# Moving a weight load, a bank cycle and a buffer order inside an attention and FFN kernel

**Profile.** One profiled execution on the slowest core, in us unless ns is written; L12 is line 12 of the kernel. 1 busy time (PEld: TensorE's weight loads), 2 busy tenths in 40 slices (PEclk: granted clock), 3 DMA queues, 4 the chain that ended last, 5 costly groups with the idle time before them and its releaser, 6 DMA issues.

```text
span 7908.2 us, 107940 instructions; the slowest of 8 cores (7878.9 to 7908.2 us)
## 1 busy us (share of the span) xinstructions
PE 6770.0 (86%) x43624; PEld 3400.0 (43%) x43624; DVE 993.7 (13%) x2180; ACT 2004.6 (25%) x2296; POOL 558.0 (7%) x1192
## 2 busy tenths in 40 slices
PE   7999987569999897667999888777699998977777
PEld 3444433324444344433444334554344443455553
DVE  1000002230000011122000001111300001010002
ACT  2111011211120014521121012664121200056660
POOL 0000001100000001100000000000000000000000
PEclk9999998789999998888999999888899999989998
DMA  4554342153444441034344443101543444410005
GB/s 93 78 76 70 69 83 46 37 156 69 75 75 72 77 76 28 23 97 111 75 77 76 67 86 59 25 17 40 151 75 75 77 66 81 81 28 23 23 12 128
DMA packets 240203, 544.23 MB, mean 69 GB/s; under 512 B 103841, under 2 KB 112161, under 8 KB 232033
## 3 DMA queue, kind: packets, MB, share of 16 engines
q0 software_dynamic: 93392, 377.58, 28.1%
q1 hardware_dynamic: 127890, 126.18, 5.4%
q10 hardware_dynamic: 18432, 33.56, 1.7%
HBM read 864.31 MB, written 50.33 MB: 116 GB/s over the span
## 4 chain that ended last, share of the span: by engine, by line
PE 62%; ACT 13%; DMA 10%; DVE 7%; issue 4%; POOL 2%; ACTq 1%; DVEq 0%; SPq 0%; POOLq 0%
PE pball L419 31%; PE pball L473 15%; ACT a2p L732 11%; PE pball L644 3%; PE pball L765 3%; PE pball L582 3%; PE pball L557 3%; DVE a2p L812 2%; DMA x<-x 2%; DMA out<-x 2%; DMA ar<-wq 2%; POOL a2p L741 2%; PE pball L716 2%; DMA ar<-wk 1%; PE pball L876 1%
## 5 line engine op out<-in xcount | busy, mean ns | idle before, releaser
L419 PE MATMUL pball<-ar 128*128 128x512 bf16 x11264 | 2441.0, 380 | 5.2 <-DVE ar L295 5.2
L419 PEld LDWEIGHTS pball<-ar 128*128 128x128 bf16 x11264 | 1103.9, 98 | 1340.8 <-issue 17.4
L732 ACT ACTIVATE a2p<-pball,sc_tok 128x1024 bf16<-128x1024 f32 (+3 forms) x1152 | 1201.7, 1043 | 1337.0 <-PE pball L716 638.2
L473 PE MATMUL pball<-ar 128*128 128x512 bf16 x5632 | 1266.0, 386 | 89.3 <-DVE scrA L487 83.1
L765 PE MATMUL pball<-ar,a2p 128*128 128x128 bf16 x8448 | 912.3, 225 | 203.8 <-DVE ar L837 104.9
L765 PEld LDWEIGHTS pball<-ar,a2p 128*128 128x128 bf16 x8448 | 782.1, 104 | 399.3 <-issue 314.5
L716 PE MATMUL pball<-ar 128*128 128x512 bf16 x2304 | 746.2, 413 | 182.7 <-ACT a2p L732 177.1
L473 PEld LDWEIGHTS pball<-ar 128*128 128x128 bf16 x5632 | 556.1, 99 | 798.5 <-issue 162.7
L772 PE MATMUL pball<-ones_col,a2p 128*128 128x1 bf16 x8448 | 846.5, 171 | 0.0
L772 PEld LDWEIGHTS pball<-ones_col,a2p 128*128 128x128 bf16 x8448 | 735.2, 98 | 120.1 <-issue 32.8
L430 ACT ACTIVATE a2p<-pball,gsc_s 128x512 bf16<-128x512 f32 x352 | 241.9, 687 | 1866.3 <-PE pball L419 1839.5
(11 more groups left out here) (92 smaller groups left out, 2276.8 us busy)
## 6 DMA issues: line engine op xcount, KB each, us to landing
ar<-gw POOLq DMA_DIRECT2D x176, 512.0 KB, 6.2
ar<-uw POOLq DMA_DIRECT2D x176, 512.0 KB, 8.2
ar<-dw POOLq DMA_DIRECT2D x176, 512.0 KB, 5.1
ar<-wq POOLq DMA_DIRECT2D x64, 512.0 KB, 5.1
x<-x ACTq DMA_DIRECT2D x128, 256.0 KB, 3.6
ar<-wc POOLq DMA_DIRECT2D x16, 2048.0 KB, 15.6
out<-x SPq DMA_DIRECT2D x128, 256.0 KB, 3.2
x_buf<-x SPq DMA_DIRECT2D x16, 1024.0 KB, 6.3
```

The costliest lines, as they stand in the source:

```text
L419: b.op("tensor", lambda e, half=half, cg=cg, ts=ts, bank=bank, slot=slot: e.matmul(pb[bank][:, 0:512], gu_sl(slot, half, cg), xnT_sl(cg, t ...
L473: b.op("tensor", lambda e, ic=ic, tc=tc, slot=slot: e.matmul(pb[tc][:, 0:512], hdn_sl(ic, tc * 128, 128), dn_sl(slot, ic % 4), start=(ic = ...
L732: b.op("scalar", lambda e, src=src, dst=dst, j=j, jh=jh: e.activation(dst, src, AF.Square, scale=sc_tok[:, j * 8 + jh:j * 8 + jh + 1]), ma ...
```

**Timings so far.**

| | before |
|---|---|
| median of 3 runs | 8466.15 us |
| the 3 runs | 7914.85, 8562.7, 8466.15 us |
| profiled execution, its own time | 7909.61 us |
| span of the slowest core in it | 7908.2 us (cores 7878.9 to 7908.2) |
| TensorE busy | 6770.0 us, 86% |
| ScalarE busy | 2004.6 us, 25% |
| VectorE busy | 993.7 us, 13% |
| mean granted TensorE clock | 0.927 of full speed |

**Reference program.**

```python
# x: (8, 4096, 2048); H=8 key heads, R=2, D=128, INTER=5632
def attn(xn):
    q = (xn @ Wq).reshape(B, T, H * R, D)
    k = (xn @ Wk).reshape(B, T, H, D)
    v = (xn @ Wv).reshape(B, T, H, D)
    log_g = log_sigmoid(6.906768 + xn @ Wg)          # (B, T, H)
    logG = cumsum(log_g, axis=1)                     # repeated for R
    a = (q k^T / sqrt(D)) ** 2 * exp(logG[t] - logG[s])   # causal, else 0
    y = (a @ v) / (sum(a) + 1e-6)
    return y.reshape(B, T, H * R * D) @ Wc + bc
def ffn(xn):
    return ((silu(xn @ gate_w.T * gate_s) * (xn @ up_w.T * up_s)) @ down_w.T) * down_s
xn = layernorm(x)
out = x + attn(xn) * silu(ffn(xn))
```

**Modification.** The load of Wv in one piece (16 slices of 1024 columns, in f32 8 MB) is gone from its place. Four loads of a quarter each are issued instead, behind the issues of the slices 1, 3, 5 and 7 of Wk. The sixteen transposes write to four PSUM banks in turn (2, 3, 0, 1) instead of two. Head 0 of the attention takes K and V slot 0 instead of slot 1, and the K load of every head waits for the last Q matmul; before, the K loads to slot 1 waited for the last down matmul only.

```diff
-                    b.dma("gpsimd", g_wv, wv_st, wv_d, waits=[(tm, s3_done)])
-                    wv_rdy = (g_wv, g_wv.n)
...
                         wslice = (g_wq[slot], g_wq[slot].n)
+                        if kd % 2 == 1:
+                            q4 = (kd - 1) // 2
+                            b.dma("gpsimd", g_wv, wv_st[:, q4 * 4:q4 * 4 + 4, :],
+                                  wv_d[:, q4 * 4:q4 * 4 + 4, :],
+                                  waits=[(tm, s3_done)])
...
+                    wv_rdy = (g_wv, g_wv.n)
                     for tc in range(NTC2):
...
+                    tp_cyc = [2, 3, 0, 1]
                     for jl in range(NTC2):
...
-                        bk = 2 + (jl % 2)
+                        bk = tp_cyc[(2 * jl) % 4]
...
-                        bko = 2 + (jl % 2 == 0)
+                        bko = tp_cyc[(2 * jl + 1) % 4]
...
-                        slot = (jh + 1) % 2
-                        kb_early = slot == 1 and NT * 128 >= 4096
+                        slot = jh % 2
                         b.dma("sync", s_kb[slot], kb_sl(slot, 0, SCH * 128),
                               ksc_d[jh, :, 0:SCH * 128],
-                              waits=[kb_free[slot],
-                                     (tm, s3_done) if kb_early else (tm, s5_done),
+                              waits=[kb_free[slot], (tm, s5_done),
                                      (s_ke[0], s_ke[0].n), (s_ke[1], s_ke[1].n)])
```

**Forecast.** The prediction took TensorE to bound the stages around the change. Its terms, -92 + 12 - 9 + 8 = -81 us, took the median of 8466 us to 8385 us, with a range of 7800 to 8500 us.

**Effect.** Run time went down by 0.78%.

The change gains a little under 1%: the ratio to the kernel before is 0.9922, with a 95% interval of 0.9898 to 0.9946. On the 7913 us that the kernel before takes in its shorter executions this is 62 us less (43 to 81).

A forecast was written before the change was run, and what follows sets the result against it.

The forecast's parts named there:

- a stall of 92 us: Start of the K projection: TensorE's wait for the first Wk slice behind Wv, 92 us over four blocks, goes almost wholly.
- 12 us given back in the K projection: K projection: a Wv quarter plus a Wk slice is tight beside two K products, costing 3 us a block, 12 in all.
- -9 and +8 us at the start of the attention: Before the first attention matmul: transposes' bank waits shrink by at best 9 us; head 0's later K/V loads cost 8 us.
- The other side: K projection and attention start: quarters delay slices 106 us, head 0's loads cost 40 us; 8520 us. Slower by over 2%: 3%.

**Why the prediction was right.**

**The main cause.** Before the change the first slice of Wk was issued behind the whole 8 MB of Wv on the same queue, and TensorE stood still at the start of the K projection for about 21 us in each of the four blocks (18 to 26 us, cores 4 to 7). Issuing that slice first removes the stall: the time from the gate projection to the first K matmul fell from 113.3 to 28.2 us over the four blocks. With that move alone it fell to the same 28.2 us; with everything but that move it stayed at 112.2 us. The mean span of a core, over the executions at the higher granted clock, fell by 70 us with the whole change, by 66 us with that move alone, and by 9 us with the rest alone.

**The sum.** The forecast was -81 us, 1%, from a stall of 92 us, 12 us given back in the K projection, and -9 and +8 us at the start of the attention. On 8466 us this is a ratio of 0.9904; measured was 0.9922 (0.9898 to 0.9946). As a mean of cores 4 to 7 the terms were -85.1, +16.6 and -3.4 us, together -72. The forecast stall was 7 us too large, the part given back 5 us too small, and the start of the attention 2 us better than forecast. The mechanism of each was right. The predicted median of 8385 us is no test of it: the median of all runs moved from 8383 to 8253 us, 130 us, and the stated range was 700 us wide.

**The stall** was read rightly, and so was the choice to count as the same stall a wait of 26.3 us that the profile put down to the gate polynomial on VectorE. The K matmul has no wait for that polynomial; on core 5 the gate stage fell by 91.0 us, which is 66.1 + 26.3 us to within 1.4 us. Had the label been taken at its word, 26 us, more than a quarter of the stall, would have been missing. The 92 us were core 5's; the mean of four cores is 85.1 us.

**The K projection** is the mis-sized term: +12 us were forecast and +16.6 us came. The forecast had its reason right, that a quarter with a slice on the queue too is tight beside two products, but its 3 us a block follow from no row, so that they came this near is in part luck. (A product is the 32 matmuls on one slice of Wk.) Worked out from the traces, as sums over the four blocks and means of cores 4 to 7, the stage is made of:

| | before | after | after, with no load of Wv |
|---|---|---|---|
| its matmuls back to back at full clock | 221.4 us | 221.4 us | 221.4 us |
| waits between them, up to the first V matmul | 5.5 us | 22.8 us | 8.0 us |
| matmuls made longer by a granted clock below 1 | 7.7 us | 6.1 us | 0.8 us |
| rest | 1.3 us | 2.2 us | 1.5 us |
| the stage | 235.9 us | 252.5 us | 231.7 us |

The first row is the V projection, which has as many matmuls of the same shape and took 221.4 us in each kernel. Some matmul records are missing, so the rows are good to about 1 us. Of the 16.6 us, 17.3 are waits. The clock, for which the forecast had no term, gave back 1.6 us only.

First the clock. In the third block of the kernel before, the windows (us, busy time of the engines, then granted clock, DMA share and GB/s) are the stall, a piece of it, the first K product behind it, and the second:

```profile
4630.00:4651.00 21.00, 0.52 (x3) 0.01 (x1) 3.43 (x5) 2.65 (x5) 0.00 (x0) 0.62 0.92 190
...
4638.00:4642.00 4.00, 0.00 (x0) 0.00 (x0) 0.00 (x0) 0.00 (x0) 0.00 (x0) 0.50 0.85 184
...
4651.00:4661.00 10.00, 9.52 (x35) 4.03 (x36) 8.17 (x16) 0.50 (x2) 0.00 (x0) 0.77 0.13 26
4661.00:4668.00 7.00, 7.00 (x34) 3.19 (x33) 2.36 (x4) 1.29 (x3) 0.53 (x2) 1.00 0.59 114
```

While TensorE stood, the granted clock fell from full speed (2.4 GHz) to the half (1.2 GHz), a mean of 0.62 over the stall, and the first product ran part of its time at the half, a mean of 0.77. From its first matmul to that of the second product it took 8.9 us instead of 6.9 us. The Trainium skill says in "TensorE: Matmul & The Clock Gate", What's actually happening, that "the default state is throttled, and activity releases the throttle"; this trace agrees, with 0.50 late in the stall and 1.00 from the second product on.

Without the stall the clock stays at 1.00 at the start of the stage, and in the third block on core 5 throughout. But in 12 of the 16 cases (four blocks on four cores) it now falls later, inside the stage. In the first block on core 5 (a row of TensorE's timeline, then a window) TensorE stood 4.21 us for slice 4, and its next 64 matmuls took 15.43 us instead of 13.97:

```profile
1071.15 15.43 PE L560 MATMUL pball<-ar 128*128 128x512 bf16 x64 [4.21 <-DMA ar<-wk]
```

```profile
1071.00:1074.00 3.00, 2.85 (x7) 1.12 (x8) 0.00 (x0) 1.19 (x2) 0.00 (x0) 0.50 1.04 162
```

Then the traffic, from which the waits come. In the changed kernel, the windows of the third block in the same columns hold the second K product, the start of the third, and then its end and the fourth, where a quarter of Wv, a slice of Wk and K stores run together:

```profile
4578.00:4585.00 7.00, 7.00 (x34) 3.18 (x33) 0.68 (x1) 0.43 (x1) 0.53 (x1) 1.00 0.46 79
4585.00:4592.00 7.00, 5.96 (x28) 2.51 (x27) 5.46 (x11) 2.77 (x5) 1.06 (x2) 1.00 0.65 120
4592.00:4601.00 9.00, 8.72 (x41) 3.75 (x39) 5.06 (x9) 1.32 (x3) 0.53 (x1) 1.00 1.03 198
```

There the DMA engines are full (share 1.03) and move 198 GB/s, about as much as in the old stall (0.92, 190 GB/s). The forecast gave a quarter 6.6 us of the queue, and that held: counted from the landing of the slice ahead of it, it took 6.6 us on core 5. What the forecast left out is the other traffic. The K stores went from 5.8 to 11.0 us (medians), and ScalarE's evictions wait for those stores: on core 5 by 52.7 us, where the trace of before shows no such wait. On core 5 the K matmuls waited 13.6 us for slices (8 times, 4.2 us at the longest) and 5.8 us for evictions (9 times). With no load of Wv at all the stage took 231.7 us, so Wv costs 20.8 us of the 252.5: 14.8 us of waits, 5.3 us of lost clock, and the rest.

**The start of the attention.** The forecast said at best a gain of 9 us from the banks and a loss of 4 us in each of the last two blocks, because K and V of head 0 are loaded only after the last Q matmul. On core 5 the four blocks went from 10.0, 9.9, 10.0 and 9.8 us to 7.7, 7.8, 10.3 and 11.4 us: 2.2 us off where the transposes end last, which times four is the 9 us, and it is lost where V ends last. Relative to 7.7 us the load of V cost 2.6 and 3.7 us there, against the 4 us that were forecast. In the third block V landed 9.2 us after its issue while the last transpose was done 3.8 us before that.

**The other side.** The way to a slower kernel was that each of the sixteen quarters holds up the next slice by its full 6.6 us, 106 us in all, and that the loads of head 0 cost 10 us a block. Neither came: the slices held TensorE up by 13.6 us in all on core 5, and head 0's loads by the 2.6 and 3.7 us above. No slice is needed at once, as each has a product of 6.9 us to land in, and the quarters were put behind every second slice, where two products cover them. Issued in one piece behind slice 1 instead, Wv moved the stall rather than removed it: the K projection took 279.6 us, and a little over half of the gain was left (41 us of 70).

**What to carry to other kernels.**

Where a large load and a small one share a queue, look at which is needed first, and at whether the small one's buffer comes free before the stage even begins: 1 MB behind 8 MB cost TensorE about 21 us a block, 85 us in all, and moving the large load behind it took that away. Cut the large load to what the compute between two needs can cover, and look for small transfers of other chains beside it. Where a line of the kernel waits for several semaphores, check the profile's label against the code before you believe it: here 26.3 us of a weight load stood under a VectorE polynomial.

**What was not expected of the hardware.**

- Two copies of 16 KB beside a load of 8 MB and the 1 MB slice behind it took 9.92 and 6.25 us, though SyncE issues them and GpSimd the load. In the changed kernel one took 2.04 us with no weight load under way, and the other 4.87 us beside a slice of Wk that landed 0.2 us before it. Transfers that two engines issue share the same DMA engines here. The Trainium skill says so in "DMA: Bandwidth & Descriptors", Issuing engines are not separate DMA queues, and the trace agrees by these numbers.
- Such a copy can hold TensorE although the K products do not use its data: with Wv in one piece behind slice 1, ScalarE's order put the evictions behind the tanh that reads the copy, and TensorE stood 9.99 us for a PSUM bank.
- Short waits cost clock too. A wait of 4.21 us inside the K projection was followed by 3 us at a granted clock of 0.50, and over the four blocks the K projection, with 22.8 us of short waits, lost nearly as much to the clock (6.1 us) as before behind 85 us of stall (7.7 us). With 8.0 us of waits it lost 0.8 us.
- Making one load wait moved another: the wait for the last Q matmul is on the K load alone, but V's load stands behind it in SyncE's order. Before the change, head 0's loads of the third block were issued at 4767.17 and 4768.18, over 100 us ahead of need; after it at 4804.89 and 4805.36, right behind the last Q matmul.
